# Two calls of a routed expert layer around a linear attention: each block's scatters are issued ahead of the gathers of the block four further on

**Profile.** One profiled execution on the slowest core, in us unless ns is written; L12 is line 12 of the kernel. 1 busy time (PEld: TensorE's weight loads), 2 busy tenths in 40 slices (PEclk: granted clock), 3 DMA queues, 4 the chain that ended last, 5 costly groups with the idle time before them and its releaser, 6 DMA issues.

```text
span 744.7 us, 20408 instructions
## 1 busy us (share of the span) xinstructions
PE 599.6 (81%) x7328; PEld 533.4 (72%) x7329; DVE 472.0 (63%) x1004; ACT 304.1 (41%) x892; POOL 326.4 (44%) x282
## 2 busy tenths in 40 slices
PE   1413677999999999239999998535999999999982
PEld 1312677999999997138888886325899999999952
DVE  6988897544455444467889987993445544454467
ACT  2969977344433442012323321531643344334410
POOL 1604244777777763001010010404577777777330
PEclk9999999999999999759999999556999999999995
DMA  9994523564444441920000000306444454444574
GB/s 297 375 386 123 151 73 69 144 163 120 110 116 120 125 109 50 308 87 1 2 0 0 0 2 1 114 0 171 114 109 116 120 126 112 114 119 121 170 250 146
DMA packets 109222, 90.01 MB, mean 121 GB/s; under 512 B 68608, under 2 KB 97792, under 8 KB 108800
## 3 DMA queue, kind: packets, MB, share of 16 engines
q1 hardware_dynamic: 97856, 58.58, 28.2%
q0 software_dynamic: 11328, 30.95, 13.3%
HBM read 52.27 MB, written 21.76 MB: 99 GB/s over the span
## 4 chain that ended last, share of the span: by engine, by line
PE 60%; DVE 17%; issue 7%; DMA 6%; ACT 5%; SPq 3%; POOL 1%; DVEq 1%; ACTq 0%; POOLq 0%
PE PS L884 59%; DVE W L1296 2%; ACT A L793 2%; SPq L492 2%; DVE A L1732 1%; DMA xn_rows<-A 1%; DMA A<-expert_rows 1%; DMA X<-x 1%; DVE A L1349 1%; ACT A L774 1%; DMA W<-expert_rows 1%; DVE A L1552 1%; DVE A L1550 1%; DMA expert_rows<-A,place 1%; DVE A L1359 1%
## 5 line engine op out<-in xcount | busy, mean ns | idle before, releaser
L884 PE MATMUL PS<-A,W 128*128 128x128 f16 (+1 forms) x3796 | 248.8, 227 | 23.3 <-DVE W L1296 16.4
L884 PEld LDWEIGHTS PS<-A,W 128*128 (+1 forms) x3796 | 240.0, 107 | 30.0 <-DVE W L1296 18.0
L793 ACT ACTIVATE A<-PS,b1s 128x128 f32<-128x128 f32 x600 | 161.0, 389 | 220.5 <-PE PS L884 220.5
L884 PE MATMUL PS<-W,A 128*128 (+1 forms) x1898 | 237.1, 281 | 2.7 <-DVE A L1552 2.2
L581 POOL DMA_INDIRECT A<-xn_rows,token x118 | 170.0, 1441 | 111.0 <-DVE token L1493 55.2
L884 PEld LDWEIGHTS PS<-W,A 128*128 128x128 f16 (+1 forms) x1898 | 191.2, 104 | 28.7 <-issue 1.9
L1550 DVE CAST A<-A 128x1280 f16<-128x1280 f32 x58 | 47.9, 827 | 198.8 <-ACT A L793 191.5
L598 POOL DMA_INDIRECT expert_rows<-A,place x118 | 120.1, 1018 | 101.3 <-DVE A L1560 83.0
L884 PE MATMUL PS<-A 32*128 32x128 f32 (+3 forms) x1248 | 71.7, 286 | 25.9 <-ACT A L774 22.1
L1552 DVE TENSOR_TENSOR A<-A 128x1280 f16<-128x1280 f32 x58 | 86.6, 1493 | 2.0
L884 PEld LDWEIGHTS PS<-A 32*128 32x128 f32 (+3 forms) x1248 | 57.3, 151 | 37.8 <-DVE A L1460 19.0
(11 more groups left out here) (184 smaller groups left out, 406.6 us busy)
## 6 DMA issues: line engine op xcount, KB each, us to landing
W<-w SPq DMA_DIRECT2D x24, 640.0 KB, 10.3
A<-expert_rows SPq DMA_DIRECT2D x12, 512.0 KB, 8.7
W<-expert_rows SPq DMA_DIRECT2D x12, 512.0 KB, 7.1
xn_rows<-A SPq DMA_DIRECT2D x8, 512.0 KB, 7.0
A<-b SPq DMA_DIRECT2D x2, 1536.0 KB, 7.9
X<-x SPq DMA_DIRECT2D x4, 512.0 KB, 6.0
out<-X SPq DMA_DIRECT2D x8, 256.0 KB, 2.5
A<-xn_rows,token POOLq DMA_INDIRECT x118, 3.0
```

Of the source, the lines that this page charges most:

```text
L793: return nc.scalar.activation(into[q][:, (c * W + u) * P:(c * W + u + 1) * P], hidden(q, c)[:, u * P:(u + 1) * P], ACT.Relu, bias=b1s[:, b ...
L884: return nc.tensor.matmul(out_, l, r, start=start, stop=stop_, skip_group_check=True)
```

**Starting point.**

| | before |
|---|---|
| time, median of 3 runs | 748.45 us (746.17 to 752.5) |
| time of the profiled execution | 746.88 us |
| span of the profiled execution | 744.7 us |
| TensorE matmuls busy | 599.6 us (81%) |
| VectorE busy | 472.0 us (63%) |
| GpSimd busy | 326.4 us (44%) |
| ScalarE busy | 304.1 us (41%) |
| mean granted TensorE clock | 0.929 |

**Task.**

```python
def ffn(x, Wr, br, w1, b1, w2, b2, Wp1, bp1, Wp2, bp2):      # E, K = 12, 3; H, I = 256, 640
    logits = jnp.einsum('bsh,he->bse', x, Wr) + br
    probs = jax.nn.softmax(logits, axis=-1)
    top_vals, top_idx = jax.lax.top_k(probs, K)
    ew = jax.nn.softmax(top_vals, axis=-1)
    out = jnp.zeros_like(x)
    for e in range(E):
        sel = top_idx == e
        mask = sel.any(axis=-1)
        cnt = sel.sum()
        w_e = jnp.sum(jnp.where(sel, ew, 0.0)) / jnp.maximum(cnt, 1).astype(ew.dtype)
        h = jax.nn.relu(jnp.einsum('bsh,hi->bsi', x, w1[e]) + b1[e])
        h = jnp.einsum('bsi,ih->bsh', h, w2[e]) + b2[e]
        out = out + mask[..., None].astype(x.dtype) * (w_e * h)
    pooled = out.mean(axis=1)
    phi = jax.nn.sigmoid(jax.nn.relu(pooled @ Wp1 + bp1) @ Wp2 + bp2)
    phi_mask = (phi > 0.7).astype(out.dtype)[:, :, None]
    return out * (1.0 - phi_mask * 0.8)

x = x + 0.5 * ffn(layernorm(x), ...)
x = x + attention(layernorm(x), ...)
x = x + 0.5 * ffn(layernorm(x), ...)
```

**Modification.** In GpSimd's loop over the blocks the two calls change places. Everything else is the same.

```diff
                 pool.wait_ge(place_ready, f + 1)
                 for b in range(NB):
+                    scatter(f, b)
                     if b + LAG < NB:
                         gather(f, b + LAG)
-                    scatter(f, b)
```

**After the run.** Run time went up by 4.8%.

| | before | after |
|---|---|---|
| time, median | 748.67 us (4 runs) | 785.89 us (4 runs, 783.02 to 789.15) |
| ratio, with its 95% interval | | 1.0485 (1.0453 to 1.0516) |
| span of the profiled execution | 744.7 us | 780.8 us |
| TensorE matmuls busy | 599.6 us | 603.2 us |
| mean granted TensorE clock | 0.929 | 0.931 |

What follows compares the result with a forecast made beforehand. TensorE set the pace at 6.67 us a block until a gather loop of 12.3 + 9.6 = 21.9 us over three periods bound it; at 7.25 us, 0.58 x 52 = 30 us more, giving 779 us, range 763 to 798.

Steps and rivals of the forecast that it cites:

- That only the assignment of blocks changes, not GpSimd's sequence: GpSimd's issues: cyclically the same two scatters, two gathers; block b+4's rows are asked for one block period later.
- The loop's sum of 21.9 us over three periods, 7.3 us a block: Gather loop: results to first layer 12.3 us, first layer to previous block's results 9.6 us; 7.3 us a block.
- shaded it to 7.25 for a shorter gather: Gather beside VectorE's work: about 1.5 us instead of 1.94 us, period about 7.2; 7.25 us used for the total.
- a gather that ends with VectorE's next results at 7.6 us a block: Gather overlapping VectorE's work: if it ends only with VectorE's next results, the period is 7.6 us.
- Some 52 blocks at 0.58 us, 30 us: Blocks where the loop binds, some 52 of 60: at 7.25 us a block, 0.58 x 52 = 30 us lost.
- That the first block behind each call's first gathers costs what every other does: Blocks behind weight preparation and each call's first gathers: all counted alike at 0.58 us, some 52 of 60.
- The way out that the prediction named: No slowdown: gathers 1.0 us, transposes 2.6 us, 20.0 us over three periods, 6.66 us a block, about 748 us.

**Why the prediction was right, and where its sum was short.**

The measured time is 785.9 us against 779 predicted. A slowdown was forecast, and it came, at a ratio of 1.0485.

**The main cause.** GpSimd waits for a block's results before it scatters them. Before the change, the gathers behind that wait were those of the block five further on; after it, they are those of the block four further on, asked for one block period later than they used to be. They are part of a loop: a first layer, results of the block before it 9.8 us later, both scatters and both gathers issued and landed 8.5 us after that, transposes 3.7 us more, then the next first layer in the round. It takes 22.0 us in the trace after and has three block periods to fit in, which are 20.1 us at TensorE's 6.7. Before, it had four, 26.8 us, and room to spare. TensorE therefore waits, 32.3 us in all for transposes where it had waited 2.8. What supports it is how the time goes with the length of the loop and with the periods it spans. With the gathers three blocks ahead, two periods, the kernel took 1018.6 us. With one of the two scatters moved behind the gathers, some 19.8 us of loop, the steady period of the second call was 6.70 us again and the kernel took 759.2 us. With both moved, TensorE waited once for transposes, 2.9 us, and the kernel took 764.8 us, for a cost outside the loop (a slower read on TensorE).

**That only the assignment of blocks changes, not GpSimd's sequence.** Right, and it follows from the code: with the scatters first and the gathers five blocks ahead, the list is that of the kernel before but for the place of one wait. That form took 748.4 us, a ratio of 0.9993 (0.998 to 1.0007), so that wait costs nothing; as a test of the cause it says no more than that.

**The loop's sum of 21.9 us over three periods, 7.3 us a block.** Right, to 0.1 us: 22.0 us, and 7.3 us a block in the steady parts of the two calls. The prediction then shaded it to 7.25 for a shorter gather. It need not have: the critical gather was stretched to 1.92 us in the round that starts at 198.35 us. It runs beside VectorE's subtraction and ends with the weighing behind it, at 214.77 against 214.73. The prediction had put a gather that ends with VectorE's next results at 7.6 us a block; it ended so, but these results came 6.6 us after the ones before them, since TensorE's wait falls elsewhere in the round, and the sum stayed at 22.0. The Trainium skill, page "SBUF — State Buffer", section "Who interferes with whom", says that a VectorE instruction with two SBUF inputs contends with a GpSimd instruction that reads SBUF. The trace agrees as far as a gather issued 0.4 us into the subtraction takes 1.9 us and one clear of it 1.0; the stretch, though, lasted through the next VectorE instruction too. With one scatter moved behind the gathers, the last gather before VectorE's instructions took 1.06 us, and the steady period was back at 6.70 us.

**Some 52 blocks at 0.58 us, 30 us.** The product came out, by two misses that offset each other. From the fifth to the 29th block the two calls lost 16.8 and 14.4 us, 31.2 us together: 48 periods at 0.65 us.

**That the first block behind each call's first gathers costs what every other does.** This step failed, and it is where the 37 us differ from the 30. The prediction had the blocks of the first gathers free and all others at 0.58 us; the second call's fifth block, the first of the others, cost 5.3 us. Its gathers used to be issued before the first scatter. Now the first of them was issued at 547.8, behind both scatters. This first round took 25.4 us instead of 22.0, from the first layer at 531.75 to the one at 557.13: the results came 12.2 us after the first layer instead of 9.8, and the gathers and transposes took 1.0 us more. The first layer at 557.13 had waited 3.50 us and then took 5.15 us instead of 3.5, at a granted clock of 0.66 in that stretch. In the first call the same blocks run beside the preparation of the weights at over 10 us a block, and there the start cost nothing.

**The price of the clock.** It was not a term of the sum and mattered only where the waits are long. With the gathers three blocks ahead TensorE waits 8.6 us at a time, the first layer behind it runs at a granted clock of 0.60 and takes 5.7 us, and as that first layer is part of the loop, the loop grows from 22.0 to some 24 us (24.35 in one round). That run took 1018.6 us where the same 22.0 us over two periods had been expected to give 950 to 985. The Trainium skill, page "TensorE: Matmul & The Clock Gate", section "Part 1: The HAM clock gate", gives the idle level as 1.2 GHz, half of full speed; 5.7 us against 3.5 with a clock of 0.60 fits that. In the steady rounds after the change, with waits of 1.7 us, the clock stayed at full speed.

**The way out that the prediction named.** It had said that gathers of 1.0 us and transposes of 2.6 us would bring the loop under TensorE's pace. Neither came: 1.92 us and 3.6 us in the round read. No run was made with shorter transposes. With a single scatter ahead of the gathers, the last gather took 1.06 us, the loop was shorter by that and by the scatter moved, and only 10 us of loss were left.

**What to carry to other kernels.**

A prefetch distance is a number of periods, and a loop through it has a latency: add up one round, from the event that lets the prefetch start to that event again, and divide by the periods it spans. If that is close to the pace of the bottleneck, as 21.9 / 3 against 6.7 us, moving the prefetch behind one more wait takes a whole period out of the distance, even where the engine's list of instructions is the same. Raising the distance by one gives it back at once, here because it restores the old list; reordering issues within the turn may open the loop too, but it moves what overlaps what, and another engine may pay.

**What the runs showed that was not expected.**

- The wait of a loop over three periods gathers on one block in three (8.5, 6.8, 6.65 us), so a single period read from the timeline would have shown either no loss or nearly three times the mean one.
- TensorE's read of two expert numbers took 0.54 or 0.8 to 0.9 us, by its phase. Before, the slow one was the first layer's and hidden; with the gathers ahead of the scatters but behind the wait for results, it was the second layer's, and with some 0.9 us on average the steady period was 0.34 us longer, 16 us in the kernel. Where a single read there took 0.54 us, the period was 6.72 us again. What makes the read slow is not known.
